# Sandwich layer with routed experts on one core: norm factors of the rounds moved from GpSimd to VectorE, and extra TensorE products in the first chain

**Profile.** One profiled execution on the slowest core, in us unless ns is written; L12 is line 12 of the kernel. 1 busy time (PEld: TensorE's weight loads), 2 busy tenths in 40 slices (PEclk: granted clock), 3 DMA queues, 4 the chain that ended last, 5 costly groups with the idle time before them and its releaser, 6 DMA issues.

```text
span 257.7 us, 5786 instructions
## 1 busy us (share of the span) xinstructions
PE 230.0 (89%) x1253; PEld 165.6 (64%) x1253; DVE 164.2 (64%) x736; ACT 135.5 (53%) x502; POOL 171.5 (67%) x216
## 2 busy tenths in 40 slices
PE   8879874969989849999999999999999999989980
PEld 3758663445454415344888888888888888879340
DVE  3964987649585948586975555655655556531595
ACT  2955692475535532555555555555555555511771
POOL 7963757886878787877776766666666666670630
PEclk9995997799968995999999999999999999999996
DMA  6797001110111111155123333332323233116973
GB/s 171 207 342 194 0 21 54 45 53 32 53 44 43 44 43 52 43 147 167 57 82 88 104 82 90 85 97 77 91 77 98 73 92 81 46 33 201 396 259 123
DMA packets 28314, 26.33 MB, mean 102 GB/s; under 512 B 7014, under 2 KB 22259, under 8 KB 28288
## 3 DMA queue, kind: packets, MB, share of 16 engines
q1 hardware_dynamic: 22448, 15.38, 21.3%
q0 software_dynamic: 4320, 8.53, 10.3%
q10 hardware_dynamic: 1520, 2.10, 2.3%
HBM read 14.77 MB, written 11.68 MB: 103 GB/s over the span
## 4 chain that ended last, share of the span: by engine, by line
PE 58%; POOL 12%; DVE 11%; issue 7%; ACT 6%; DMA 4%; POOLq 1%; ACTq 0%; DVEq 0%
PE bank L1310 13%; POOL expert_rows L521 8%; PE bank L1284 7%; PE bank L1285 6%; PE bank L1286 6%; PE bank L1302 6%; PE bank L1213 5%; PE bank L1265 3%; POOL rstd L513 3%; DMA xnT<-expert_results 2%; PE bank L1225 2%; PE bank L1186 2%; PE bank L1110 2%; DVE X L1081 2%; PE bank L1122 2%
## 5 line engine op out<-in xcount | busy, mean ns | idle before, releaser
L540 POOL DMA_INDIRECT expert_results<-eo,rowt x71 | 69.4, 978 | 34.5 <-issue 31.7
L521 POOL DMA_INDIRECT expert_rows<-src,slot x64 | 63.9, 998 | 22.1 <-issue 16.2
L1030 DVE TENSOR_TENSOR work<-work,bank 128x256 f32<-128x256 f32 x71 | 29.9, 421 | 41.4 <-ACT work L709 41.2
L709 ACT ACTIVATE work<-bank 128x256 f32<-128x256 f32 x71 | 27.3, 385 | 46.3 <-PE bank L1286 46.2
L1310 PE MATMUL bank<-down,work 128*128 x284 | 43.9, 277 | 0.0
L1310 PEld LDWEIGHTS bank<-down,work 128*128 128x128 f32 x284 | 37.2, 191 | 1.1 <-issue 0.2
L1284 PE MATMUL bank<-gu_hi,rh 128*128 x71 | 34.2, 482 | 0.0
L1213 PE MATMUL bank<-xT,gu_f 128*128 128x512 f32 x64 | 33.6, 654 | 0.2 <-ACT silT L620 0.2
L716 ACT ACTIVATE work<-bank 128x256 f32<-128x256 f32 x71 | 27.8, 392 | 0.7 <-PE bank L1302 0.7
L1285 PE MATMUL bank<-gu_lo,rh 128*128 x71 | 28.2, 397 | 0.0
L1286 PE MATMUL bank<-gu_hi,rl 128*128 x71 | 28.0, 394 | 0.0
(11 more groups left out here) (187 smaller groups left out, 431.7 us busy)
## 6 DMA issues: line engine op xcount, KB each, us to landing
rowt<-expert_rows SPq DMA_DIRECT2D x71, 66.0 KB, 1.9
X<-n_L_attn_in_sequence_bwc SPq DMA_DIRECT2D x8, 256.0 KB, 4.1
X<-expert_results SPq DMA_DIRECT2D x8, 256.0 KB, 6.7
xnT<-expert_results ACTq DMA_DIRECT2D x8, 256.0 KB, 7.4
out<-X SPq DMA_DIRECT2D x7, 256.0 KB, 2.7
expert_results<-eo,rowt POOLq DMA_INDIRECT x71, 2.3
gu_f<-in_L_ffn_gate_proj_w SPq DMA_DIRECT2D x1, 1024.0 KB, 6.6
gu_f<-in_L_ffn_up_proj_w SPq DMA_DIRECT2D x1, 1024.0 KB, 9.5
```

What stands on the lines that cost most here:

```text
L521: nc.gpsimd.indirect_dma_start(rows_d, bass.IndirectOffsetOnAxis(ap=slot[i % SRC][:, n // TOPK, n % TOPK:n % TOPK + 1], axis=0), src[i % S ...
L540: nc.gpsimd.indirect_dma_start(res_d, bass.IndirectOffsetOnAxis(ap=rowt[v][:, P:P + 1].bitcast(U32), axis=0), eo[v][:], None, bounds_check ...
L709: nc.scalar.activation(sgate[v % 2], gu_ps[v % 2][:, 0:M], ACT.Silu).then_inc(slot_silu, 1)
L1030: nc.vector.tensor_tensor(hid[v % 2], sgate[v % 2], gu_ps[v % 2][:, M:2 * M], ALU.mult).then_inc(slot_hid, 1)
```

**Old kernel.**

- time, three runs: 260.1, 261.86, 265.44 us (median 261.86)
- the profiled execution: 259.63 us
- its span, first to last instruction: 257.7 us
- around the span: 1.9 us
- granted TensorE clock, mean: 0.939
- busy: PE, PEld, DVE, ACT, POOL: 230.0, 165.6, 164.2, 135.5, 171.5 us

**Computes.**

```python
# x: (2, 2048, 128)
def _layernorm(x, eps=1e-5):
    return (x - mean(x)) / sqrt(var(x) + eps)          # over the last axis, 128 wide

x = x + _layernorm(attention(_layernorm(x)))            # first half
x = x + _layernorm(experts(_layernorm(x)))              # second half

def attention(x):                    # linear: no softmax, 16 heads of 8 columns
    p    = x @ proj                                    # b n w k
    dots = (p @ metric) @ p.T
    return (dots @ p).reshape(B, W, C) @ mixer_w.T + mixer_b

def experts(x):                      # 8 routed experts, each row to 2 of them, and a shared one
    logits = x @ gate_w.T
    idx    = top_2(logits + beta)
    probs  = sigmoid(logits[idx])
    e(x)   = (silu(x @ gate_e) * (x @ up_e)) @ down_e   # 128 -> 256 -> 128
    return sum over the 2 chosen: probs * e(x), plus shared(x)
```

**Change tried.**

1. On GpSimd, `powers(1)` is issued before the loop of rounds and the loop holds no `powers` any more. Rounds' factors with i from 2 to 7 are made on VectorE.
2. `variance2` and `residual` scale what they write to `vpe` by -0.5 for these rounds (same instructions, other constants).
3. A new function `inverse_root(i, n)`, n from 0 to 9, issues one small VectorE instruction each (128x8 numbers, 128x4 in the last round): the start value from the bits of the number (n = 0), and three Newton steps of three instructions (1 to 9). It is called ten times in each of rounds 1 to 6, between the instructions of the round: 0 and 1 around `low`, 2 to 6 inside `choose`, 7 behind it, 8 and 9 inside `places`. The last one sends `rstd3_done`.
4. In the first chain, TensorE issues two products of zeros behind link 1 and two behind `router_weights`; the bank that these products write is 7, not 2. The bias products of `attention(0)` and `attention(1)` are issued behind links 3 and 4, ahead of the wait for A.

```diff
+    SEED = 0x5f3759df - (1 << 22) - (1 << 30)
+        trial = sb("trial", [P, 2, G])
-        warm_ps = bank[2]
+        warm_ps = bank[7]
             powers(0, hi=1)
             powers(0, lo=1)
             ln1(QS + 3)
+            powers(1)
             for i in range(STEPS):
-                if i + 1 < STEPS:
-                    powers(i + 1, hi=2 if i + 2 < STEPS else 1)
                 gp.wait_ge(src_x_done, i + 1)
                 gp.wait_ge(src_done, i + 1)
                 scatter(i)
...
+            def inverse_root(i, n):
+                if not 2 <= i < STEPS:
+                    return
+                u, k = i % 2, 2 if i + 1 < STEPS else 1
+                y, t, half = rstd[u][:, 0:k, :], trial[:, 0:k, :], vpe[u][:, 0:k, :]
+                at = (i - 2) * 9
+                if n == 0:
+                    dve.wait_ge(vpe3_done, i + 1)
+                    if k == 2:
+                        dve.wait_ge(vpe2_done, i + 2)
+                    nc.vector.tensor_scalar(y.bitcast(I32), half.bitcast(I32), -0.5, float(SEED), ALU.mult,
+                                            ALU.add).then_inc(root_c, 1)
+                else:
+                    dve.wait_ge(root_c, at + n)
+                    if n % 3 == 1:
+                        nc.vector.tensor_tensor(t, y, y, ALU.mult).then_inc(root_c, 1)
+                    elif n % 3 == 2:
+                        nc.vector.tensor_tensor(t, t, half, ALU.mult).then_inc(root_c, 1)
+                    else:
+                        nc.vector.scalar_tensor_tensor(out=y, in0=t, scalar=1.5, in1=y, op0=ALU.add,
+                                                       op1=ALU.mult).then_inc(rstd3_done if n == 9 else root_c, 1)
...
+                inverse_root(i + 1, 0)
                 low(i - 1)
+                inverse_root(i + 1, 1)
                 choose(i)
+                inverse_root(i + 1, 7)
...
-            def attention(i):
-                b = i // QS
+            def attention_bias(i):
                 if i == 0:
                     pe.wait_ge(bias_ready, 2)
-                if i % QS == 0:
-                    pe.wait_ge(chain_sb[b], 5)
-                pe.wait_ge(xnT_done, i + 1)
                 if i >= 2:
                     pe.wait_ge(x1_done, (i - 1) * G)
                 mm(attn_ps[i][:, :], ones_r[:], bc(bias_2[:], 1, [2, G, C]), start=True, stop=False,
                    skip_group_check=True)
+            def attention(i):
+                b = i // QS
+                if i >= 2:
+                    attention_bias(i)
+                if i % QS == 0:
+                    pe.wait_ge(chain_sb[b], 5)
+                pe.wait_ge(xnT_done, i + 1)
...
             link(0, 1, S_sb[0][:], Wf)
+            warm_up(2)
             link(0, 2, Wf, T1[0][:])
             metric_W()
             pe.wait_ge(prep_sb, 2)
             router_weights()
+            warm_up(2)
             link(0, 3, Gm[0][:], mixT[:])
+            attention_bias(0)
             pe.wait_ge(LT_sb, 1)
             link(0, 4, LT[:], R_sb[0][:])
+            attention_bias(1)
             attention(0)
             attention(1)
```

More of the change, by code:

```diff
@@ L272, in build_sandwich @@
         rstd2_done = sem("rstd2_done")
+        root_c = sem("root_c")
         x1_done = sem("x1_done")
@@ L801, in variance2 @@
                     second_power(i - 2)
-                nc.vector.tensor_scalar(vpe[(i - 1) % 2][:, 1, :], sumsq[i % 2][:], 1.0 / P, EPS, ALU.mult,
+                by = 1.0 if i <= 2 else -0.5
+                nc.vector.tensor_scalar(vpe[(i - 1) % 2][:, 1, :], sumsq[i % 2][:], by / P, by * EPS, ALU.mult,
                                         ALU.add).then_inc(vpe2_done, 1)
@@ L821, in residual @@
                 after(dve, rstd3_done, i - 1)
-                nc.vector.tensor_scalar(vpe[i % 2][:, 0, :], mv3[i % 2][:, :, 1], EPS, None, ALU.add).then_inc(vpe3_done, 1)
+                if i < 2:
+                    nc.vector.tensor_scalar(vpe[i % 2][:, 0, :], mv3[i % 2][:, :, 1], EPS, None,
+                                            ALU.add).then_inc(vpe3_done, 1)
+                else:
+                    nc.vector.tensor_scalar(vpe[i % 2][:, 0, :], mv3[i % 2][:, :, 1], -0.5, -0.5 * EPS, ALU.mult,
+                                            ALU.add).then_inc(vpe3_done, 1)
+            def inverse_root(i, n):
[16 more added lines that the diff above has]
+                        nc.vector.tensor_tensor(t, t, half, ALU.mult).then_inc(root_c, 1)
+                    else:
+                        nc.vector.scalar_tensor_tensor(out=y, in0=t, scalar=1.5, in1=y, op0=ALU.add,
+                                                       op1=ALU.mult).then_inc(rstd3_done if n == 9 else root_c, 1)
             def normalise(i):
@@ L832, in choose @@
                 CH = 3
-                def link(ins, n):
-                    ins.then_inc(choose_c, 1)
-                    dve.wait_ge(choose_c, i * CH + n)
                 dve.wait_ge(logits_mm, i + 1)
                 nc.vector.tensor_tensor(lgb[:], lg_ps, bc(beta_bc[:], 1, [P, G, E]), ALU.add).then_inc(lgb_done, 1)
+                inverse_root(i + 1, 2)
                 dve.wait_ge(lgb_done, i + 1)
@@ L842, in choose @@
                     last = nc.vector.max(mx[:, n, :], lgb[:, n, :])
-                link(last, 1)
+                last.then_inc(choose_c, 1)
+                inverse_root(i + 1, 3)
+                dve.wait_ge(choose_c, i * CH + 1)
                 for n in range(G):
                     last = nc.vector.max_index(ix[:, n, :], mx[:, n, :], lgb[:, n, :])
-                link(last, 2)
-                link(nc.vector.tensor_tensor(chosen[:], iota8[:].unsqueeze(1).unsqueeze(1).to_broadcast([P, G, TOPK, E]),
-                                             bc(ix[:, :, 0:TOPK], 3, [P, G, TOPK, E]), ALU.is_equal), 3)
+                last.then_inc(choose_c, 1)
+                inverse_root(i + 1, 4)
+                dve.wait_ge(choose_c, i * CH + 2)
+                nc.vector.tensor_tensor(chosen[:], iota8[:].unsqueeze(1).unsqueeze(1).to_broadcast([P, G, TOPK, E]),
+                                        bc(ix[:, :, 0:TOPK], 3, [P, G, TOPK, E]), ALU.is_equal).then_inc(choose_c, 1)
+                inverse_root(i + 1, 5)
+                dve.wait_ge(choose_c, i * CH + 3)
                 after(dve, prefix_mm, i)
@@ L854, in choose @@
                                         ALU.mult).then_inc(prob_c, 1)
+                inverse_root(i + 1, 6)
                 dve.wait_ge(prob_c, i * 2 + 1)
@@ L870, in places @@
                                       ids[:, :, i // QS, i % QS * G:(i % QS + 1) * G])
+                inverse_root(i + 1, 8)
                 dve.wait_ge(place_c, i * 3 + 2)
@@ L874, in places @@
                 nc.vector.tensor_tensor(carry[:], carry[:], pre_ps[:, G, :], ALU.add).then_inc(place_c, 1)
+                inverse_root(i + 1, 9)
                 dve.wait_ge(place_c, i * 3 + 3)
```

**Outcome.** New time over old: 0.970, so faster.

The kernel after takes 252.77 us as the median of four runs (250.23 to 255.35), beside 263.18 for four runs of the kernel before on the same chip (260.1 to 265.44). The ratio is 0.970 (95% interval 0.964 to 0.975); it counts only the runs near each kernel's fastest and leaves the slow ones out, so it isn't 252.77 over 263.18. The time lies in the predicted range, 2.3 us above the forecast, and nearer to the clock rival's 253.5 than to 250.5. The forecast's own ratio, 250.5 over 261.86 or 0.957, lies outside the measured interval.

| | before | forecast | after |
|---|---|---|---|
| profiled execution, us | 259.63 | 250.1 | 253.11 |
| its span, us | 257.7 | | 251.3 |
| granted clock, mean | 0.939 | | 0.944 |
| scatter 2 begins | 59.84 | 59.1 | 62.14 |
| TensorE's round 3 begins | 60.40 | 59.7 | 64.01 |

A forecast was written before the change was run, and what follows sets the result against it. GpSimd's queue of transfers and powers was taken as the bound. 6.4 + 2.7 + 1.0 - 0.3 - 0.3 = 9.5 us off 259.63 gave 250.1, plus 0.4 for 250.5; range 247.0 to 255.5.

The forecast's parts named there:

- the clock rival: Low TensorE clock after the new wait ahead of slot 12, or in a round, costs about 3 us: 253.5; chance 0.2.
- GpSimd's queue bounds the rounds: Rounds 3 to 6 are set by GpSimd's eight transfers and a power queued behind them, 11.5 us a round.
- the powers: Taken off GpSimd, scatters 2 to 6 take 51.3 us in place of 57.7: 6.4 us won up to scatter 7.
- the port: New VectorE instructions in rounds 3 to 6 lengthen GpSimd's transfers through the shared port: 0.3 us lost, bounds 0 and 6.4.
- The slack of slot 12: Slot 12's rows arrive at 133.1 against TensorE's 135.78, so TensorE can come 2.7 us sooner beyond GpSimd's gain.
- TensorE's rounds: Rounds 3 to 5 take 9.14 us each, round 6 10.1, round 7 9.6; slots start at 107.8, 11.2 us sooner.
- The small instructions: Ten new VectorE instructions a round cost 0.6 us a round, bounds 0 and 2.0; TensorE loses 0.3 in rounds 1 and 2.
- the first chain's term of 1.0 us: Earlier bias products and zeros bring squares(0) forward 1.0 us, bounds -0.6 and +1.35, and everything up to scatter 2 with it.
- the mask: In rounds 1 and 2 TensorE waits for the mask, which the added instructions delay; scatter 2 comes 0.3 us later.
- the sum: 6.4 + 2.7 + 1.0 - 0.3 - 0.3 = 9.5 us off the profiled 259.63: 250.1.
- The forecast's own terms: Uncertainty of start, slack and port terms gives 248 to 252.5, before the range was widened to 247.0 to 255.5.

The follow-up runs named there:

- roots alone: Kernel after without the four products of zeros and with bias products back behind the wait for A; powers still moved to VectorE: 252.85 us, ratio 0.970.
- start edits alone: Kernel before, powers on GpSimd, plus only the first chain's products of zeros and earlier bias products: 261.54 us, ratio 1.0057.
- the doubled instructions: Kernel after with a second independent, unread VectorE instruction of the same size for each of the 60 root instructions: 254.47 us, ratio 0.973.
- the delayed queue: Kernel after with three unread powers of 128x8 numbers on GpSimd ahead of scatter 7: 261.13 us, no sound ratio.
- fastest version: Kernel after with 34 more products of zeros in TensorE's waits before round 3 and 12 more ahead of slot 12's wait: 249.00 us, ratio 0.957.

**Why the prediction was right, and which term was off.**

- **GpSimd's queue bounds the rounds: right.** Taking the powers out won 6.0 us from scatter 2 to scatter 7; the terms were 6.4 for the powers less 0.3 for the port. The roots alone bring the whole ratio, delaying GpSimd again moves the end by about as much, and in the kernel before a full clock from 35 to 84 us brings nothing.
- **The slack of slot 12: right.** The first store came 3.7 us sooner, slot 12 6.35 us: 2.65 beside a term of 2.7. The wait was to be 2.1 us and is 1.08, because TensorE's block began 4.3 us later than forecast and GpSimd's row of transfers only 3.0.
- **TensorE's rounds: right.** 47.5 us from round 3 to the slots beside 47.4, and full clock in all of them. By parts: 27.6 us up to round 6 beside 27.7, 10.6 for round 6 beside 10.1, 9.4 for round 7 beside 9.6.
- **The small instructions: smaller than said.** They were to cost 0.3 us in rounds 1 and 2. From the logits to the mask, VectorE of round 2 took 57.51 - 54.55 = 2.96 us before and 59.72 - 56.80 = 2.92 us after (from TensorE's first logits product to its first product with the mask), so they cost nothing there. In round 1 it was 2.94 and 2.92.
- **The port: smaller than said.** The transfers' mean is 984 ns, beside 998 before. The transfer at 76.50 is lengthened by 0.5 us, and what stands beside it is the old product of 128x512 numbers (76.47 0.69), as in the earlier trace rows. VectorE's timeline around it:

```profile
76.39 0.17 DVE L847 TENSOR_SCALAR rstd<-vpe 128x8 int32<-128x8 int32 x1
76.47 0.69 DVE L924 TENSOR_TENSOR gu_lo<-gu_f,gu_hi 128x512 fp32r<-128x512 f32 x1
...
80.71 0.16 DVE L854 TENSOR_TENSOR trial<-trial,vpe 128x8 f32<-128x8 f32 x1
80.79 0.22 DVE L913 TENSOR_REDUCE slot<-picked 128x8 uint32<-128x64 f32 x1
80.92 0.15 DVE L914 TENSOR_TENSOR carry<-carry,bank 128x8 f32<-128x8 f32 x1
80.99 0.16 DVE L856 SCALAR_TENSOR_TENSOR rstd<-trial,rstd 128x8 f32<-128x8 f32 x1
```

  The last four also show where the new instructions lie: one `trial` and one `rstd` between the kernel's own, 0.07 to 0.13 us apart.
- **The step that failed** is the first chain's term of 1.0 us: "Everything behind it up to scatter 2 moves along." The local gain was real, and larger than the 1.35 us called the most: squares(0) begins at 19.49 and not 21.30. What didn't hold is that it moves along. Scatter 2 was to begin 0.7 us sooner (1.0 less 0.3 for the mask) and began 2.3 us later. These 3.0 us are all but 0.1 of the 3.1 us that the first store lacks, and of the 3.0 us between 250.1 and 253.11. The text did say that TensorE "may then lie at the low clock a little later instead", and took 0.6 us of loss as its bound; the bound was what was too narrow. Full clock at 18 us is followed by waits of 1.62 and 1.15 us; the low clock follows and takes 1.1 us up to `attention(3)` and 1.2 us more in the eight shared products.
- **The wider step behind it**: the sum starts rounds 1 and 2 from the kernel before's clock and gives no term to another one. The start edits are one way to lose it, not the only one: the roots alone, with the old start, have 0.74 in 53:60 and 0.59 in 60:64 and round 3 at 63.07. Taking the start edits out again therefore gains nothing in the median. Where this stretch had the full clock, in the version without the zeros, the sum's times came out within 0.2 us.
- **The clock rival** (0.2) had the right mechanism, and in the kernel after another place: not at slot 12 or in rounds 3 to 7, but ahead of round 3. Its number, 253.5, is the nearest of all; that is in part luck, since it was priced for slot 12. At slot 12 it shows where the wait is 2.02, 3.45 and 5.32 us (0.89, 0.89, 0.82), and not at 0.93 or 1.08. So a wait of the 2 us that the forecast itself counted on was followed by a lower clock in the one profile that has it.
- **Why the time lies in the range**: the range was widened to take in this rival. The forecast's own terms ended at 252.5, below the measured 252.77.

That the low clock between 25 and 35 us follows the start edits is shown by eight profiles, one execution each. Wherever the zeros of the first chain give 1.00 (once 0.95) in 18.10:24.90 and nothing is added behind, 24.90:35.00 has 0.50 to 0.66 (kernel after, its repeat, the start edits alone, the doubled instructions, the delayed queue). Where the first stretch stays at 0.51 to 0.56, the second has 0.96 to 1.00 (kernel before, roots alone, no zeros). Filling the waits gives 1.00 and 0.83 or 1.00. That the two waits are the cause is supported by this last pair, but the zeros there fill other waits too, and no run fills these two alone. The Trainium skill (TensorE: Matmul & The Clock Gate, section "HAM oscillation — how this bites in real kernels") describes for another kernel how TensorE's waits for transfers bring the clock down, so that the work behind them starts slow. This trace agrees in kind: the clock is 0.51 behind the waits of 1.62 and 1.15 us, here for VectorE.

Open: why the low clock comes in 53 to 64 us as well, in the roots alone and not in the version without zeros. It changes from run to run: four runs of the kernel after have clocks of 0.938 to 0.968 and spans of 253.4 to 248.2 us, and those at 0.967 and 0.968 were not profiled. Which wait tips it isn't settled.

**What to carry to other kernels.**

An engine that issues indirect transfers one by one can bound a loop although it computes little; move small arithmetic off its in-order queue, and give it to an engine that has holes, as VectorE had here at 9.56 us busy of 10. A saving in the first part of a TensorE kernel isn't a saving at the end: look in the windows where the low clock goes next, and book the gain only from the start of the stage that bounds. Products of zeros in TensorE's waits held the clock here and were worth about another 1% (0.957 beside 0.968 and 0.970), but only after the powers were out of GpSimd's queue; where TensorE was still at the low clock and had no wait, they delayed real work.

**What the hardware showed that was not expected.**

- Holding the clock also narrows the spread: the fastest version's six runs lie within 1.1 us (248.42 to 249.49), those of the kernel after on another chip within 6.3 us (250.3 to 256.64).
- Twelve products of zeros of 128x512 take 2.75 us at the full clock, 0.23 us each; where the clock was 0.66 five took 1.84 us, 0.37 each, and became a delay.
- Ten more instructions of 128x8 numbers a round, on a VectorE with 95% busy time, cost 0.1 to 0.2 us.
- From slot 12 to the last slot the kernels need 87.1 to 87.6 us with a clock of 1.00 in 124:140 and no later wait for rows, 88.3 and 88.7 with 0.89, and 89.8 with 0.82.
